# The last attention's plan of slots dealt anew, and the copy of its turned probabilities moved from VectorE to ScalarE

**Trace summary.** One profiled execution on the slowest core, in us unless ns is written; L12 is line 12 of the kernel. 1 busy time (PEld: TensorE's weight loads), 2 busy tenths in 40 slices (PEclk: granted clock), 3 DMA queues, 4 the chain that ended last, 5 costly groups with the idle time before them and its releaser, 6 DMA issues. The chain is left out here.

```text
span 2889.6 us, 61662 instructions
## 1 busy us (share of the span) xinstructions
PE 2611.2 (90%) x19392; PEld 2248.1 (78%) x19392; DVE 2162.0 (75%) x4930; ACT 1577.3 (55%) x4413; POOL 1516.6 (52%) x1789
## 2 busy tenths in 40 slices
PE   7999999879999987999994999999588888888896
PEld 6888888758888866999884988888467677776675
DVE  5888878757888874777776688787657777777776
ACT  5888887744455442445443334344256666666665
POOL 2666666733344340545544245444446666666665
PEclk9999999979999988999997999999789999999999
DMA  2111111121221213232232121212110101010100
GB/s 94 52 51 51 51 51 51 54 90 42 75 76 51 82 46 107 73 109 85 97 126 97 36 76 51 76 51 67 56 59 27 51 25 51 25 51 25 51 17 34
DMA packets 146992, 176.14 MB, mean 61 GB/s; under 512 B 5825, under 2 KB 146881, under 8 KB 146881
## 3 DMA queue, kind: packets, MB, share of 16 engines
q1 hardware_dynamic: 146880, 174.74, 18.4%
HBM read 111.81 MB, written 62.91 MB: 60 GB/s over the span
## 5 line engine op out<-in xcount | busy, mean ns | idle before, releaser
L779 ACT ACTIVATE l_sc<-l_sc,l_nm 128x128 f32<-128x128 f32 x1536 | 536.3, 392 | 47.3 <-POOL l_fold L1027 41.1
L477 PE MATMUL l_ps_proj<-w_hi,l_hT_hi 128*128 128x384 f32 x960 | 365.6, 381 | 10.6 <-DVE l_lin L1830 8.0
L1027 POOL TENSOR_TENSOR l_fold<-l_fold 128x384 f32<-128x384 f32 (+4 forms) x704 | 344.9, 490 | 51.6 <-issue 1.4
L1027 POOL TENSOR_TENSOR l_fold<-l_sc 128x768 f32<-128x768 f32 x128 | 236.2, 1845 | 209.0 <-DVE l_rc L888 110.3
L479 PE MATMUL l_ps_proj<-w_hi,l_hT_lo 128*128 128x384 f32 x960 | 324.2, 338 | 0.0
L478 PE MATMUL l_ps_proj<-w_lo,l_hT_hi 128*128 128x384 f32 x960 | 324.1, 338 | 0.0
L686 PE MATMUL l_ps_r<-ident,l_sc 128*128 128x128 f32 x1536 | 208.5, 282 | 74.6 <-DVE l_sc L908 36.5
L686 PEld LDWEIGHTS l_ps_r<-ident,l_sc 128*128 128x128 f32 x1536 | 174.6, 144 | 107.4 <-issue 53.2
L468 PE MATMUL l_ps_proj<-l_hT_hi,w_hi 128*128 128x512 f32 x576 | 248.5, 431 | 9.7 <-DVE l_hT_lo L453 7.6
L470 PE MATMUL l_ps_proj<-l_hT_hi,w_lo 128*128 128x512 f32 x576 | 228.9, 397 | 0.0
L469 PE MATMUL l_ps_proj<-l_hT_lo,w_hi 128*128 128x512 f32 x576 | 227.9, 396 | 0.0
(11 more groups left out here) (282 smaller groups left out, 7850.8 us busy)
## 6 DMA issues: line engine op xcount, KB each, us to landing
l_x<-mid SPq DMA_DIRECT2D x32, 768.0 KB, 4.6
mid<-l_x SPq DMA_DIRECT2D x30, 768.0 KB, 3.9
l_x<-in_x_dram SPq DMA_DIRECT2D x16, 768.0 KB, 4.7
l_adj<-in_adj_dram SPq DMA_DIRECT2D x48, 256.0 KB, 4.5
l1a_x<-mid SPq DMA_DIRECT2D x16, 768.0 KB, 7.0
l1b_x<-mid SPq DMA_DIRECT2D x16, 768.0 KB, 6.7
h_mid<-l1a_cs SPq DMA_DIRECT2D x15, 768.0 KB, 4.6
mid<-l1b_x SPq DMA_DIRECT2D x15, 768.0 KB, 7.9
```

What stands on the lines that cost most here:

```text
L477: mm(out, hi, self.w_hi[m][:, c, :], start=(c == 0), stop=False)
L779: last = nc.scalar.activation(sc[g % 2][:, i, c, :], sc[g % 2][:, i, c, :], ACT.Exp, bias=nm[g % 2][:, i, c:c + 1], **row_sum)
L1027: nc.gpsimd.tensor_tensor(out, wide[:, :, :, 0:n], wide[:, :, :, n:2 * n], ALU.add).then_inc(folded, 1)
```

**Old kernel.**

| | before |
|---|---|
| time, median of 3 runs | 2890.28 us (2889.75 to 2893.85) |
| time of the profiled execution | 2891.34 us |
| span in its profile | 2889.6 us |
| TensorE (PE) busy | 2611.2 us, 90% |
| TensorE weight load (PEld) busy | 2248.1 us, 78% |
| VectorE (DVE) busy | 2162.0 us, 75% |
| ScalarE (ACT) busy | 1577.3 us, 55% |
| GpSimd (POOL) busy | 1516.6 us, 52% |
| mean granted TensorE clock | 0.968 |

**Computes.**

```python
def _L3_gnn_ref(x, encoding_bias, Wq, Wk, Wv, bv, Wo, bo):
    q = (x @ Wq.T).reshape(B, N, NUM_HEADS, HEAD)
    k = (x @ Wk.T).reshape(B, N, NUM_HEADS, HEAD)
    v = (x @ Wv.T + bv).reshape(B, N, NUM_HEADS, HEAD)
    a = jnp.einsum('bnhd,bmhd->bhnm', q, k) * SCALE + encoding_bias[:, None, :, :]
    pad_mask = jnp.all(a == 0, axis=-1)
    a = jnp.where(pad_mask[..., None], -jnp.inf, a)
    a = jax.nn.softmax(a, axis=-1)
    a = jnp.nan_to_num(a)
    o = jnp.einsum('bhnm,bmhd->bnhd', a, v).reshape(B, N, HIDDEN)
    return o @ Wo.T + bo
...
h = jnp.maximum(_layernorm(x, axis=-1), 0.0)
x = x + _L3_gnn_ref(h, adj, L3_gnn_Wq, ...)
```

**Patch.** In the plan of the last attention (l3):

- the exponentials of a graph are issued in three pieces of four heads, in slots 2 to 4, where there were four pieces of three heads in slots 2 to 5; the inversion of the row sums comes one slot earlier; the output projection and its addition to x come one slot earlier;
- the turning of the layer-normed rows (`h`, `h_lo`) is spread evenly, one graph in every four slots, and `apply` too; the statistics and the inverse deviation are made one quad further ahead (`ahead=1`), for which the ring of x gets two quads more, the first quad's statistics are made in iteration -1, and a load of x is issued ahead of the store;
- the projection pieces are spread 15, 2, 24, 7 over each four slots (15, 15, 9, 10 before).

Both halves of the turned probabilities are now copied by ScalarE, one after the other; VectorE copied the second. The first attention keeps its plan, and ScalarE already copied both halves there.

```diff
--- before.py
+++ after.py
@@ -63,13 +63,14 @@
 ATTENTION_PLAN = dict(
     scores=[0, 4, 8, 12], weigh=[0, 4, 8, 12], max=[1, 5, 9, 13], exp=[3, 7, 11, 15], exp_pieces=3,
     turn=[6, 10, 14, 18], pt=[6, 10, 14, 18], values=[8, 12, 16, 20], o=[9, 13, 17, 21],
-    h=[9, 11, 13, 15], h_lo=[10, 12, 14, 16], stats=[2, 2, 3, 3], eps=4, apply=[6, 7, 8, 9])
+    h=[9, 11, 13, 15], h_lo=[10, 12, 14, 16], ahead=0, stats=[2, 2, 3, 3], eps=4, apply=[6, 7, 8, 9])
 LAYER0_PLAN = dict(ATTENTION_PLAN, halve=[6, 10, 14, 18], invert=[10, 14, 18, 22], turn_back=[10, 14, 18, 22],
                    divide=[11, 15, 19, 23], add=[12, 16, 20, 24], bias=7, load=[13, 24, 9, 29])
-LAYER3_PLAN = dict(ATTENTION_PLAN, exp=[2, 6, 10, 14], exp_pieces=4, halve=[1, 5, 9, 13], halve_on=[3, 7, 11, 15],
-                   invert=[6, 10, 14, 18], scale=[6, 10, 14, 18], turn=[7, 11, 15, 19], pt=[7, 11, 15, 19],
-                   values=[9, 13, 17, 21], o=[10, 14, 18, 22], out=[14, 18, 22, 26], y=[15, 19, 23, 27],
-                   load=[15, 15, 9, 10])
+LAYER3_PLAN = dict(ATTENTION_PLAN, exp=[2, 6, 10, 14], halve=[1, 5, 9, 13], halve_on=[3, 7, 11, 15],
+                   invert=[5, 9, 13, 17], scale=[6, 10, 14, 18], turn=[7, 11, 15, 19], pt=[7, 11, 15, 19],
+                   values=[9, 13, 17, 21], o=[10, 14, 18, 22], out=[13, 17, 21, 25], y=[14, 18, 22, 26],
+                   h=[3, 7, 11, 15], h_lo=[4, 8, 12, 16], ahead=1, stats=[3, 7, 11, 13], eps=14, apply=[1, 5, 9, 13],
+                   load=[15, 2, 24, 7])
 
 
 def due_in(n, slots):
@@ -504,7 +505,8 @@
     masked = beta is not None
     TILES = 3 + 3 + G
     PIECES = TILES * C
-    ph = Phase(nc, ctx, name, quads, consts, x_in, x_out, adj, weights, m0, first, 3 if masked else 4)
+    ph = Phase(nc, ctx, name, quads, consts, x_in, x_out, adj, weights, m0, first, 3 if masked else 4,
+               ring_quads=RING if masked else RING + 2)
     ph.TILES = TILES
     sb, ps, sem, real = ph.sb, ph.ps, ph.sem, ph.real
     PLAN = LAYER0_PLAN if masked else LAYER3_PLAN
@@ -582,6 +584,10 @@
 
         return max(g + 1 - G * (out // SLOTS) - (G if out % SLOTS >= slot else 0) for g, out in enumerate(PLAN["out"]))
 
+    def normed(j):
+
+        return j + 1 + PLAN["ahead"]
+
     def turns_before(q, g):
 
         slot = PLAN["out"][g]
@@ -621,8 +627,12 @@
                     if due(G * (j - 1)):
                         sp.wait_ge(scores_taken, G * (j - 1))
                 sp.dma_start(ph.adj[par][:], quad_of(adj, j)).then_inc(ph.adj_landed[par], 16)
-            ph.store_x(sp, j - 2, par)
-            ph.load_x(sp, j + 2, par)
+            if PLAN["ahead"]:
+                ph.load_x(sp, j + 2, par)
+                ph.store_x(sp, j - 2, par)
+            else:
+                ph.store_x(sp, j - 2, par)
+                ph.load_x(sp, j + 2, par)
             ph.load_next(sp, j)
 
         pipeline(nc, sp, quads, iteration)
@@ -809,7 +819,7 @@
                     for back, g in due_in(n, [slot + p for slot in PLAN["exp"]]):
                         exponentials(j - 1 - back, g, p)
                 for back, g in due_in(n, PLAN["pt"]):
-                    for k in range(2 if masked else 1):
+                    for k in range(2):
                         take_probs(j - 1 - back, g, k)
                 if not masked:
                     for back, g in due_in(n, PLAN["o"]):
@@ -867,15 +877,6 @@
                 if due(G * (j - 1)):
                     dve.wait_ge(pv_done, G * (j - 1))
             nc.vector.tensor_tensor(v[par][:, g, :], ph.ps_proj[t % 2][:, 0:D], bv_rows[:], ALU.add).then_inc(v_taken, 1)
-
-        def take_probs(q, g, k):
-            if not real(q):
-                return
-            e = G * q + g
-            dve.wait_ge(pt_turned[k], e + 1)
-            if due(e - 1):
-                dve.wait_ge(pv_done, e - 1)
-            nc.vector.tensor_copy(half(pt[g % 2], k), half(square, k)).then_inc(pt_taken[k], 1)
 
         def invert_sums(q, g):
 
@@ -964,6 +965,10 @@
         def iteration(j, par):
             if isinstance(j, int) and j == 0:
                 prepare()
+            if PLAN["ahead"] and isinstance(j, int) and j == -1:
+                for g in range(G):
+                    ph.norm_stats(dve, 0, 0, g)
+                ph.norm_eps(dve, 0)
             for n in range(SLOTS):
                 ph.first_lo(dve, j, n)
                 ph.next_lo(dve, j, n)
@@ -980,8 +985,6 @@
                     for back, g in due_in(n, PLAN["divide"]):
                         divide_rows(j - 1 - back, g)
                 else:
-                    for back, g in due_in(n, PLAN["pt"]):
-                        take_probs(j - 1 - back, g, 1)
                     for back, g in due_in(n, PLAN["y"]):
                         take_y(j - 1 - back, g)
                 for back, g in due_in(n, PLAN["invert"]):
@@ -995,9 +998,9 @@
                     if t >= 2 * C:
                         take_v(j, par, t - 2 * C)
                 for _, g in due_in(n, PLAN["stats"]):
-                    ph.norm_stats(dve, j + 1, 1 - par, g)
+                    ph.norm_stats(dve, normed(j), normed(par) % 2, g)
                 if n == PLAN["eps"]:
-                    ph.norm_eps(dve, j + 1)
+                    ph.norm_eps(dve, normed(j))
                 if masked and n == PLAN["bias"]:
                     make_bias(j, par)
 
@@ -1046,9 +1049,11 @@
             if not masked and isinstance(j, int) and j == 0:
                 pool.wait_ge(ph.rows_in, 32)
                 pool.wait_ge(ph.x_landed[0], 16)
+            if PLAN["ahead"] and isinstance(j, int) and j == -1:
+                ph.norm_rstd(pool, 0)
             for n in range(SLOTS):
                 if n == PLAN["eps"]:
-                    ph.norm_rstd(pool, j + 1)
+                    ph.norm_rstd(pool, normed(j))
                 for back, g in due_in(n, PLAN["halve"]):
                     halve(j - 1 - back, g, range(FOLDS if masked else 1))
                 if masked:
```

**Estimate beforehand.** It took the last attention as bound by TensorE's own work plus about 12% of waits between engines. Of 1.34 us a graph, 0.85 gone less 0.2 given back, times 64, made 42 us: 2848 us, range 2820 to 2885.

**After the run.** Change in run time: +1.4%.

The changed kernel took 2930.18 us (median of 4 runs, 2929.76 to 2933.15), the kernel before 2891.95 us beside it: a ratio of 1.0135, 95% interval 1.0117 to 1.0152. It is slower by 38 us. The profiled execution has a span of 2931.3 us, 41.7 more than before.

What follows compares the result with a forecast made beforehand.

Steps and rivals of the forecast that it cites:

- TensorE's wait of 0.68 us a graph: Last attention, ahead of turning the probabilities: the wait for the scaled halves, to shrink as scaling gets a slot more slack.
- The waits ahead of the output projection: Last attention: TensorE's 0.39 us a graph, targeted by projection pieces placed between values and turning.
- ahead of turning the normed rows: Last attention: TensorE's 0.27 us a graph for the addition to x, targeted by earlier output and addition and evenly spread turning.
- the forecast of 0.65 us a graph: Last attention, net gain: 0.85 us a graph of waits gone less 0.2 given back, over 64 graphs.
- ScalarE's two copies in a row: Last attention: the second half's copy queues behind the first, freeing banks for next scores about 0.66 us later; charged 0.2 a graph.
- The way to slower: Last attention: ScalarE's second copy late behind four exponentials, TensorE waiting 0.6 us before scores; plus 38 us, 2928 us; slower 0.15.
- the full clock: Last attention: TensorE, busy 44.1 and 43.9 us of 50, was said to hold the full clock.

**Why the prediction was wrong.**

**The main cause.** The change moved the layer norm's variances from slot 4 to slot 14, a slot in which GpSimd also scales half of the probabilities. GpSimd's program has the inverse deviation first in its slot; it needs variances that VectorE makes last in the same slot. Once a quad GpSimd stood 4.5 us for them with the scaling ready behind it, and TensorE stood 3.65 us for the scaled half. With that one order turned round, the inverse deviation behind the scaling, the changed kernel took 2867.5 us instead of 2930.2: 62.7 us, where the whole loss against the kernel before was 38.

**The step that failed.** The prediction gave the move of the norm no term, neither a cost in slot 14 nor a gain in slot 4. It said that the exponentials end and the sums are inverted a slot earlier, so that the scaling has a slot more of slack and TensorE's wait of 0.68 us a graph for it shrinks. It never followed GpSimd's own program through slot 14. The wait became 1.25 us a graph (32.5 us in 26 graphs), two thirds of it in one wait a quad. Even with the order put right it stayed at about 0.7 us a graph, now for VectorE's half. VectorE's scaling took 1.62 us there instead of 0.96 (last section), which is a likely part of it; no run isolates that.

**What was right, and what only looks so.** The waits ahead of the output projection (0.39 us a graph) and ahead of turning the normed rows (0.27) went, as forecast. With the order put right the change is a gain: 26.5 us against the kernel before, where 42 were forecast. In twelve middle quads the gain is 34.2 us (45.0 us a quad against 47.9), and the forecast of 0.65 us a graph would make 31 there; 9.7 us came back after quad 14, and what that is made of is open. But the agreement is luck in the main, for the gain came by a way that the prediction didn't name. In the old plan, with VectorE copying, the norm one quad ahead and the inverse deviation behind the scaling, those two waits still stood (0.44 and 0.27 us a graph), and it took 2864.8 us, 27.7 less than before. The new plan with the same copy and the same order took 2862.6, a difference that the noise covers. In the middle quads the new plan was ahead by 1.1 us a quad (44.7 against 45.8), 0.28 us a graph, where 0.71 us a graph of waits had gone; at the end of the stage it lost this again. The waits had moved in part: TensorE's wait for the scaled halves was 0.2 us a graph in that old plan (5.5 us in 28 graphs) and 0.7 in the new one (21.5 us in 29).

**The copy.** 0.2 us a graph (13 us) was charged for ScalarE's two copies in a row. In the changed kernel VectorE's copy put back gave 10.8 us; with the order put right it gave 4.9, with overlapping intervals. In the old plan the move to ScalarE made the kernel 15.5 us faster. So the charge was of the right size in the changed kernel alone, and its sign depends on the plan. Why the old plan gained is not shown: VectorE's copy stood 1.4 us a graph for the turning there, but it stood 1.9 us in the changed plan, where it was the faster choice.

**The way to slower.** The prediction gave one, with 2928 us: ScalarE late with the second copy, 0.6 us before every scores step. TensorE did wait there in the changed kernel, 0.34 us a graph (8.8 us in 26 graphs). The time came out within 2 us of the 2928, but in the main by another mechanism: the kernel with VectorE's copy back still took 2919.4 us, and the copy alone, in the old plan, made the kernel faster. A time that fits is no proof of the reason behind it.

**The clock.** After each 3.65 us stand TensorE's matmuls of 384 columns followed each other at 0.32 us instead of 0.17 to 0.18, and the granted clock of the stage was 0.93 to 0.97 instead of 1.00: some stretches at 1.2 GHz instead of 2.4. The prediction had taken the full clock for granted. With the order turned round it was 1.00 again. The Trainium skill (TensorE: Matmul & The Clock Gate, "What's actually happening") says that the throttled state is the default and that activity releases it; the trace agrees, with the fall behind a stand and the return behind work. With a stand a quad took 4.8 us longer (49.86 against 45.04 with the order turned round). The stand explains 3.65 of them; the rest, some 1.2, is put down to the clock and what follows on it, which no run separates.

**The norm's part and the plan's part.** In the old plan with the old copy, the norm one quad ahead and in slot 14 made the kernel 14.8 us slower, and with the inverse deviation behind the scaling 27.7 us faster than before. That is as much as the whole change with the same repair gained (26.5), so no gain of the new spread of pieces and turnings over that can be seen in the time. The likely source is slot 4: GpSimd stood about 3 us a quad there for the variances (21.5 us in 7 times), ahead of a fold that was ready. The longer ring and the load ahead of the store came with the move, and their part was not measured.

**What to carry to other kernels.**

When a step moves to another slot, write down for each engine what stands in that slot before and behind it, and where in its slot the producer makes the input: a small instruction (1 us, 128x4) that waits at the head of an in-order engine holds up all the ready work behind it. Put such a step behind the ready work of its slot. When a profile shows two long waits with about the same count, here once a quad, look at the two side by side in the timeline before blaming the engine that got new work.

**What the runs showed of the hardware.**

VectorE and GpSimd hindered each other in these kernels where both read two operands from SBUF. The scaling, by both engines in each kernel, in the groups from 2400 to 2720 us (columns: busy us, mean ns). Before:

```profile
L1034 POOL TENSOR_TENSOR l_sc<-l_sc,l_rc 128x768 f32<-128x768 f32 x27 | 60.6, 2243 | 38.2 <-DVE l_rc L900 38.2
...
L908 DVE TENSOR_TENSOR l_sc<-l_sc,l_rc 128x768 f32<-128x768 f32 x27 | 25.9, 958 | 0.9
```

With the change and the order on GpSimd turned round:

```profile
L909 DVE TENSOR_TENSOR l_sc<-l_sc,l_rc 128x768 f32<-128x768 f32 x29 | 47.0, 1620 | 0.0
...
L1037 POOL TENSOR_TENSOR l_sc<-l_sc,l_rc 128x768 f32<-128x768 f32 x29 | 42.7, 1472 | 21.1 <-DVE l_rc L901 21.1
```

Before, VectorE started just ahead of GpSimd, took 0.96 us, and GpSimd 2.24. In the changed plan VectorE adds an output to x first, so GpSimd starts first and takes 1.47, and VectorE takes 1.3 to 1.85 us, 1.62 on average. Alone each was fast: in the changed kernel, in the slot where GpSimd stood idle, VectorE took 0.95 us (at 2416.14) and GpSimd, later, 1.47 (at 2420.21). So in these rows whichever came first ran at its own pace; the later one paid 0.8 us (GpSimd) or 0.4 to 0.9 us (VectorE). It reaches tiny instructions too. In the kernel before, beside GpSimd's fold of 1.85 us from 2426.79 on, this one of twelve columns took 1.77 us, ten times its usual 0.17, and ended when the fold did:

```profile
2426.90 1.77 DVE L892 SCALAR_TENSOR_TENSOR l_pad<-l_totals,l_pad 128x12 f32<-128x12 f32 x1
```

The Trainium skill (GPSIMD Engine Reference, "Specifications") says that GpSimd's SBUF interfaces are shared with VectorE, with contention where a VectorE instruction has two SBUF inputs. The trace agrees, and gives the price above.
